# Set-up blocks of a cross-attention reordered among the maxima, and four context tiles normalised by GpSimd

### What does this kernel compute?

```python
xn = layer_norm(x, g1, b1)            # context, 2048 x 128
ln_lat = layer_norm(latents, g2, b2)  # 128 x 128
q = ln_lat @ Wq
kv = jnp.concatenate([xn, ln_lat], axis=1) @ Wkv
k, v = jnp.split(kv, 2, axis=-1)
q, k, v = (to_heads(q), to_heads(k), to_heads(v))
weight = jnp.einsum('bhld,bhnd->bhln', q * scale, k * scale)
weight = jnp.where(full_mask[:, None, None, :], weight, neg)
weight = jax.nn.softmax(weight.astype(jnp.float32), axis=-1).astype(q.dtype)
out = jnp.einsum('bhln,bhnd->bhld', weight, v)
return out.transpose(0, 2, 1, 3).reshape(b, l, heads * dim_head) @ Wout
```

### What does the change do?

The second half of the context (tiles 8 to 15) was normalised half by VectorE (tiles 8 to 11) and half by ScalarE; VectorE's four tiles go to GpSimd, with a semaphore `k_xp` of their own. The statistics are taken in quarters, the last quarter after the first queries. The four "wv" fills move to the maxima 1, 3, 5 and 7; the pairs (0, 2) and (4, 6) of "wvo" fill the score banks that held the transposed keys; the pair (1, 3) becomes a step of the `mx` banks after "mT". The queries of the second pass move from before the scores to between the second and third scores, and VectorE makes their high part in place of ScalarE.

```diff
--- before.py
+++ after.py
@@ -69,11 +69,11 @@
 
 TURNS = ([("ff", 0), ("bias", 0), ("bias", 1), ("w1T", 0), ("bias", 2), ("bias", 3), ("w2T", 0), ("w1T", 1), ("w2T", 1)]
          + [(w, i) for i in range(2, 5) for w in ("w1T", "w2T")])
-BESIDE = {3: [("wk", 3)], 5: [("wv", 0)], 6: [("wv", 1)], 9: [("wvo", 0), ("wvo", 2)], 10: [("wv", 2)],
-          12: [("wv", 3)], 13: [("wvo", 4), ("wvo", 6)]}
-AFTER_MAXIMA = [("wvo", 1), ("wvo", 3)]
+BESIDE = {1: [("wv", 0)], 3: [("wv", 1)], 5: [("wv", 2)], 7: [("wv", 3)], 8: [("wk", 3)], 9: [("wvo", 0), ("wvo", 2)],
+          12: [("wvo", 4), ("wvo", 6)]}
+ON_HELD_BANKS = (0, 2, 4, 6)
 BESIDE_ROWS = [("wvo", 5), ("wvo", 7)]
-SETUP_FILLS = KEY_FILLS[:KEYS_FIRST] + sum(BESIDE.values(), []) + AFTER_MAXIMA + BESIDE_ROWS + [s for s in SETUP_STEPS if s[0] not in QUIET] + TURNS
+SETUP_FILLS = KEY_FILLS[:KEYS_FIRST] + sum(BESIDE.values(), []) + BESIDE_ROWS + [s for s in SETUP_STEPS if s[0] not in QUIET] + TURNS
 assert len(SETUP_SLOTS) <= TILES
 
 
@@ -136,7 +136,8 @@
 HELD_AFTER = {FIRST_MAXIMA[3]: 1, FIRST_MAXIMA[6]: 2}
 
 
-MX_ORDER = LATENT_STEPS + pass_steps(0) + GAP_STEPS
+PAIR_STEPS = [("pair", 0, i) for i in (1, 3)]
+MX_ORDER = LATENT_STEPS + pass_steps(0) + PAIR_STEPS + GAP_STEPS
 for _k in range(NQ):
     for _slot in mx_slots(_k):
         MX_ORDER += _slot
...
@@ -423,11 +424,18 @@
             if i % 2:
                 eng.wait_ge(k_xa, i // 2 + 1)
             else:
-                eng.wait_ge(k_xf, 2 + i // 2)
+                eng.wait_ge((k_xf, k_xp)[i // 2], (2, 1)[i // 2])
 
         def fill_bank(n):
 
+            name, i = SETUP_FILLS[n - 1]
+            if name == "wvo" and i in ON_HELD_BANKS:
+                return held[i // 2 % 2]
             return setup_banks[n % 2]
+
+        def last_fill_in_bank(n):
+
+            return max((m for m in range(1, n) if fill_bank(m) is fill_bank(n)), default=0)
 
         def tl_wait_done(eng, fill):
 
@@ -530,14 +538,30 @@
             def mm(o, l, r, start=True, stop=True):
                 return pe.matmul(o, l, r, start=start, stop=stop)
 
+            def value_outputs(v, g, banks, done):
+
+                tl_wait_done(pe, setup_fill("wv", 2 * g + 1))
+                pe.wait_ge(d_wout, 16)
+                for j in range(4):
+                    c = 4 * g + j
+                    for par in range(2):
+                        r = 64 * par
+                        ins = mm(banks[par][:, P * j:P * j + P], wvT[r:r + 64, c, v, :], wout_sb[r:r + 64, c, :])
+                        if j == 3:
+                            ins.then_inc(done, 1)
+
             def setup(name, i):
                 if name in QUIET or name == "wvo" and i // 2 % 2:
                     return
                 n = setup_fill(name, i)
                 tl = fill_bank(n)
-                before = [m for m in range(1, n) if fill_bank(m) is tl]
+                before = last_fill_in_bank(n)
+                if name == "wvo":
+                    before = max(before, last_fill_in_bank(n + 1))
+                    if i == 0:
+                        pe.wait_ge(k_tl, 2)
                 if before:
-                    tl_wait_done(pe, before[-1])
+                    tl_wait_done(pe, before)
                 if name == "wk" and i < 3:
                     pe.wait_ge((d_first, *d_wk)[i], 16)
                 if name == "wk" and i == 0:
@@ -551,17 +575,8 @@
                         last = mm(tl[:, 256 * j:256 * j + 256], weights[:, P * c:P * c + P],
                                   tt[:, :, :].rearrange("p v d -> p (v d)"))
                 elif name == "wvo":
-                    v, g = i // 4, i % 2
-                    tl_wait_done(pe, setup_fill("wv", 2 * g + 1))
-                    pe.wait_ge(d_wout, 16)
-                    tl_wait_done(pe, n - 1)
-                    for j in range(4):
-                        c = 4 * g + j
-                        for par in range(2):
-                            r = 64 * par
-                            last = mm(fill_bank(n + par)[:, P * j:P * j + P], wvT[r:r + 64, c, v, :], wout_sb[r:r + 64, c, :])
-                            if j == 3 and par == 0:
-                                last.then_inc(tl_full, 1)
+                    value_outputs(i // 4, i % 2, (fill_bank(n), fill_bank(n + 1)), tl_full)
+                    return
                 elif name == "ff":
 
                     pe.wait_ge(d_cols, 16)
@@ -631,6 +646,12 @@
                     mx_wait_done(pe, ("key", 0, i))
                 if name == "y":
                     pe.wait_ge(*((s_oc, k + 1) if k < NQ - 1 else (s_all, i + 1)))
+                if name == "pair":
+                    if i == 1:
+                        mx_start(n)
+                        mx_start(n + 1)
+                        value_outputs(0, 1, (mx, mxb[(n + 1) % MXB]), mx_full)
+                    return
                 if name == "mT":
                     pe.wait_ge(m_nm, k + 1)
                     pe.wait_ge(c_id, 2)
@@ -688,6 +709,8 @@
 
             def scores(n):
                 k, i = place(n)
+                if n == 1:
+                    tl_wait_done(pe, setup_fill("wvo", 6))
                 if n <= HELD:
                     pe.wait_ge(k_tl, n)
                 if n > 2:
@@ -763,15 +786,16 @@
                     held_keys(HELD_AFTER[step])
                 for fill in BESIDE_MAXIMA.get(step, []):
                     setup(*fill)
-            for fill in AFTER_MAXIMA:
-                setup(*fill)
             mx_step(("mT", 0, 0))
-            for step in GAP_STEPS:
+            for step in PAIR_STEPS:
                 mx_step(step)
             for fill in BESIDE_ROWS:
                 setup(*fill)
-            for n in range(1, LEAD + 1):
+            for n in range(1, LEAD):
                 scores(n)
+            for step in GAP_STEPS:
+                mx_step(step)
+            scores(LEAD)
             for n in range(1, TILES + 1):
                 k, i = place(n)
                 if n + LEAD <= TILES:
@@ -1127,7 +1151,10 @@
                     mx_read(act, step)
                     first, end = QUERY_CHUNKS[i]
                     mx_done(act.mul(qT[:, first:end, :].rearrange("p c q -> p (c q)"), mx[:, 0:P * (end - first)], 1.0 / DH ** 0.5), step)
-                elif name == "Q":
+                elif name == "pair":
+                    mx_read(act, step)
+                    mx_done(act.copy(wvo[:, 8 + i // 2:16:2, 0, 0:P], mx[:, :].rearrange("p (j d) -> p j d", j=4)), step)
+                elif name == "Q" and step not in GAP_STEPS:
                     mx_read(act, step)
                     act.copy(Qh[:, k % 2, i:i + 3:2, :, :].rearrange("p j v q -> p v j q"),
                              mx[:, :].rearrange("p (v j q) -> p v j q", v=2, j=2)).then_inc(k_h, 1)
@@ -1201,18 +1228,16 @@
             held_high(0)
             key_part(0)
             setup(*KEY_FILLS[2])
-            held_high(1)
-            key_part(1)
             for step in pass_steps(0)[2:-1]:
                 mx_step(step)
-                if HELD_AFTER.get(step) == 2:
-                    held_high(2)
+                if step in HELD_AFTER:
+                    held_high(HELD_AFTER[step])
+                if HELD_AFTER.get(step) == 1:
+                    key_part(1)
                 for fill in BESIDE_MAXIMA.get(step, []):
                     setup(*fill)
-            for fill in AFTER_MAXIMA:
-                setup(*fill)
             mx_step(("mT", 0, 0))
-            for step in GAP_STEPS:
+            for step in PAIR_STEPS:
                 mx_step(step)
             for n in range(1, LEAD + 1):
                 expo(n)
@@ -1366,8 +1391,8 @@
 
             def key_stats(j):
 
-                dve.wait_ge(d_ctx[j], 16)
-                for t in range(8 * j, 8 * j + 8):
+                dve.wait_ge(d_ctx[j // 2], 16)
+                for t in range(4 * j, 4 * j + 4):
                     ins = dve.bn_stats(stats[:, t, :], xf[:, t, :])
                 link(ins)
 
@@ -1423,8 +1448,11 @@
                     mx_done(dve.tensor_tensor(xTl[:, c], mx[:, 0:c.stop - c.start], xTh[:, c].bitcast(F32),
                                               ALU.subtract), step)
                 elif name == "Q":
+                    qh, ql = (a[:, k % 2, i:i + 3:2, :, :].rearrange("p j v q -> p v j q") for a in (Qh, Ql))
+                    if step in GAP_STEPS:
+                        mx_read(dve, step)
+                        dve.tensor_copy(qh, mx[:, :].rearrange("p (v j q) -> p v j q", v=2, j=2)).then_inc(k_h, 1)
                     dve.wait_ge(k_h, high_count(step))
-                    qh, ql = (a[:, k % 2, i:i + 3:2, :, :].rearrange("p j v q -> p v j q") for a in (Qh, Ql))
                     mx_done(dve.tensor_tensor(ql, mx[:, :].rearrange("p (v j q) -> p v j q", v=2, j=2),
                                               qh.bitcast(F32), ALU.subtract), step)
                 elif name == "max":
@@ -1466,13 +1494,15 @@
                     affine_matrices()
```

(22 more changed lines are left out.)

### What does the profiler show before the change?

One profiled execution on the slowest core, in us unless ns is written; L12 is line 12 of the kernel. 1 busy time (PEld: TensorE's weight loads), 2 busy tenths in 40 slices (PEclk: granted clock), 3 DMA queues, 4 the chain that ended last, 5 costly groups with the idle time before them and its releaser, 6 DMA issues.

```text
span 212.7 us, 3886 instructions; the slowest of 8 cores (210.1 to 212.7 us)
## 1 busy us (share of the span) xinstructions
PE 200.6 (94%) x1301; PEld 149.3 (70%) x1301; DVE 165.9 (78%) x452; ACT 148.3 (70%) x282; POOL 66.8 (31%) x90
## 2 busy tenths in 40 slices
PE   7889979999999999999999999999999989998994
PEld 2556757788788888787888788888765465766542
DVE  2789959668899789899799899889865466677572
ACT  3558647986789879999879889697836284147540
POOL 3245992399830266420365420000010201100300
PEclk9999999999999999999999999999999999979999
DMA  6999856000000000000194000000040000000000
GB/s 111 216 297 233 267 170 197 5 2 0 0 3 0 2 0 3 2 0 0 25 257 140 0 2 0 3 2 0 0 114 0 3 2 0 3 0 3 0 0 6
DMA packets 7234, 10.99 MB, mean 52 GB/s; under 512 B 784, under 2 KB 4656, under 8 KB 7088
## 3 DMA queue, kind: packets, MB, share of 16 engines
q1 hardware_dynamic: 6928, 10.64, 18.9%
q10 hardware_dynamic: 288, 0.11, 0.2%
HBM read 10.72 MB, written 0.03 MB: 51 GB/s over the span
## 4 chain that ended last, share of the span: by engine, by line
PE 80%; DVE 6%; ACT 5%; DMA 4%; issue 3%; SPq 1%; POOL 1%; POOLq 0%; DVEq 0%; ACTq 0%
PE ps_s L531 26%; PE ps_o L531 25%; PE mx L531 20%; PE setup L531 6%; DMA xf<-in_ctx 4%; ACT wvo L1100 1%; PE setup L582 1%; DVE stats L1371 1%; ACT prob L1152 1%; ACT L1177 1%; DVE xf L1385 1%; POOL lrs L1850 1%; PE ps_s L686 0%; ACT arena L1274 0%; DVE junk L1435 0%
## 5 line engine op out<-in xcount | busy, mean ns | idle before, releaser
L1152 ACT ACTIVATE prob<-ps_s,maskb 128x512 f32<-128x512 f32 x68 | 46.9, 689 | 5.8 <-PE ps_s L531 4.9
L1158 ACT CAST probh<-prob 128x512 fp32r<-128x512 f32 x68 | 42.2, 621 | 10.2 <-PE ps_o L531 8.1
L1435 DVE CUSTOM_DVE_ANT_0 junk<-mx,maskrow 128x512 bf16<-128x512 f32 x64 | 41.8, 687 | 7.3 <-PE mx L531 7.2
L454 POOL TENSOR_TENSOR probl<-prob,probh 128x512 fp32r<-128x512 f32 x25 | 32.3, 1294 | 23.2 <-ACT probh L1158 23.2
L454 DVE TENSOR_TENSOR probl<-prob,probh 128x512 fp32r<-128x512 f32 x42 | 31.2, 746 | 2.9 <-ACT probh L1158 2.5
L531 PE MATMUL ps_s<-Ql,xTh 128*128 128x512 f32 x68 | 27.4, 403 | 0.6 <-ACT prob L1152 0.4
L531 PE MATMUL mx<-xTh,Qh 128*128 128x512 f32 (+1 forms) x80 | 26.5, 392 | 0.5 <-DVE mxs L1444 0.3
L531 PE MATMUL ps_s<-Qh,xTl 128*128 128x512 f32 x68 | 26.8, 395 | 0.0
L531 PE MATMUL ps_s<-Qh,xTh 128*128 128x512 f32 x68 | 26.8, 394 | 0.0
L531 PE MATMUL ps_o<-probl,xh 128*128 128x512 f32 x63 | 25.5, 405 | 0.0
L531 PE MATMUL ps_o<-probh,xl 128*128 128x512 f32 x63 | 24.7, 393 | 0.0
(11 more groups left out here) (358 smaller groups left out, 354.1 us busy)
## 6 DMA issues: line engine op xcount, KB each, us to landing
w2q<-in_w SPq DMA_DIRECT2D x1, 1152.0 KB, 14.1
xf<-in_ctx SPq DMA_DIRECT2D x2, 512.0 KB, 7.8
xf<-in_ctxT SPq DMA_DIRECT2D x1, 1024.0 KB, 5.9
wkT<-in_ctx SPq DMA_DIRECT2D x1, 1024.0 KB, 6.9
wsq<-in_squares SPq DMA_DIRECT2D x1, 652.0 KB, 10.5
prob<-in_swiglu_out SPq DMA_DIRECT2D x1, 576.0 KB, 5.7
arena<-in_Wkv SPq DMA_DIRECT2D x1, 512.0 KB, 10.4
arena<-in_Wout SPq DMA_DIRECT2D x1, 512.0 KB, 11.9
```

What stands on the lines that cost most here:

```text
L454: eng.tensor_tensor(probl[:, n % 3, :], prob[:, n % 3, :], probh[:, n % 3, :].bitcast(F32), ALU.subtract).then_inc(s_pl[low_engine(n)], 1)
L1152: act.activation(prob[:, n % 3, :], ps_s[n % 2][:, :], ACT.Exp, bias=maskb[:, i:i + 1]).then_inc(s_exp, 1)
L1158: act.copy(probh[:, n % 3, :], prob[:, n % 3, :]).then_inc(s_ph, 1)
L1435: mx_done(dve.tensor_tensor_reduce(junk[:, MX_NUMBER[step] % MXB, :], mx[:, :], maskrow[:, 512 * c:512 * c + 512], 1.0, -3.0e38, ALU.add, ...
```

### How fast was the old version?

| what | before |
|---|---|
| median of 3 runs | 214.4 us (212.44 to 215.55) |
| the profiled execution | 214.45 us, span of its slowest core 212.7 us |
| TensorE busy | 200.6 us, 94% of the span |
| VectorE busy | 165.9 us, 78% |
| ScalarE busy | 148.3 us, 70% |
| GpSimd busy | 66.8 us, 31% |
| TensorE busy from 25 to 40 us | 4.23, 4.44 and 4.42 us of 5 each |
| TensorE busy from 40 to 70 us | 5.00 us of 5 in each stretch |
| granted clock of TensorE | 0.992 to 1.000 on the eight cores |

### What was expected?

TensorE was taken to bound the kernel. Savings of 0.7 + 1.3 + about half of 1.1, less 0.6, gave 2.0 us off 214.4, so 212.4 us, range 210.3 to 214.6 us.

### What happened to the run time?

Change in run time: +0.67%.

The changed kernel is slower: 214.69 us median (22 runs, 214.05 to 216.21) against 213.43 us (22 runs of the kernel before, beside it). The ratio is 1.0067, with a 95% interval of 1.0051 to 1.0083, or about 1.4 us. Executions in which one die ran several per cent longer at a lower clock, three in all, are left out of every figure.

A forecast was written before the change was run, and what follows sets the result against it.

The forecast's parts named there:

- the step that failed first: Four key tiles normalised on GpSimd: at most 0.46 us each, 1.8 us together, done by 20.6 us, so their transposition hardly waits.
- this way to the other side: GpSimd takes 1 us or more a tile; turned keys, maxima and splits come 2 to 3 us later, kernel about 215.5 us.
- First term: Set-up stage: TensorE's 0.7 us wait for the first normalised tiles goes, with the last four statistics moved behind them.
- Second term: Set-up stage: most of TensorE's 0.8 and 0.5 us waits for evictions ahead of paired value fills goes, 1.3 us.
- Third term: Stretch of maxima, VectorE busy without a break: it loses four normalisations, 1.11 us, of which about half counts.
- The row chain: End of maxima to lowered query rows, about 32.7 to 35.4 us: stays, and shows as a wait of perhaps 0.6 us.
- From 40 us on it never waits: TensorE bounds the kernel from 40 us on, so set-up savings ahead of the first scores reach the end whole.

### Why was the prediction wrong?

The forecast was 212.4 us, 2.0 us faster, and the kernel became about 1.4 us slower, just above the range of 210.3 to 214.6 us. Two things caused the loss, and each is shown by runs that undo it. The four normalisations on GpSimd cost 1.14 us on every core. A wait of 1.75 us that the new order opens ahead of mT let TensorE's clock drop on about half of the cores (90 of 176), at 1.28 us for each. On the slowest core the two are about equally large: its mean span fell by 0.89 us with the normalisations back on VectorE, by 0.91 us with the wait filled, and by 2.14 us with both. Without these two the reordering gains 0.48 us.

| from first key transposition to first value product | us |
|---|---|
| kernel before | 24.84 |
| reordering alone (VectorE normalises, wait filled) | 24.36, or -0.48 |
| with GpSimd's normalisation (wait filled) | 25.50, or +1.14 |
| with the clock drop, on five of eight cores | 26.79, or +1.29 |

The sum for a mean core is -0.48 + 1.14 + 1.28 x 90/176 = +1.31 us, or 1.26 us without the 9 of 216 low clocks that the kernel before has as well. The mean span of a core rose from 210.52 us (27 runs) to 211.79 us (22 runs), by 1.27 us.

- **GpSimd, the step that failed first.** The prediction took a subtraction of two inputs on a 128x128 tile, 0.46 us, as the upper bound of a normalisation on GpSimd, so that four would end at 20.6 us, with VectorE's. A row of the same engine doing another operation was no bound. The operation with two scalars to each row took 0.82 us a tile, 3.25 us for four, and TensorE waited 1.10 us for it where it transposes them. VectorE takes 0.34 us for the same operation, so one takes 2.4 times as long on GpSimd, and four in a row 2.9 times (3.25 us against 1.11). With VectorE put back in the new order the ratio to before fell to 1.0021, and the stretch shrank by 1.14 us (24.36 against 25.50 us, the wait ahead of mT filled in both). With only the move made in the old order, the kernel was 1.0047 of before and the stretch grew by 1.04 us. The prediction named this way to the other side: 1 us or more a tile, 2 to 3 us late, 215.5 us. The mechanism was right there and its condition too strict. The Trainium skill's page "GPSIMD Engine Reference" advises VectorE for elementwise work on a tile in section 4.1, and the trace agrees; it calls operations of one input "roughly line-rate" there, and the measured 2.4 times disagrees for this one, which has one tensor input and two scalars to a row.
- **The clock, which the prediction didn't have.** It priced a wait at what it lasts and no more. In the kernel before a pair of products stood between the last maxima and mT, 1.16 us of work while VectorE read the last maximum and formed the negated maxima. A wait of 0.56 us for an eviction stood ahead of it. The change puts that pair behind mT. TensorE then has nothing to do for 1.75 us, and mT, which hangs on VectorE, gains only 0.27 us by it: it starts 0.23 us behind the start of the negated maxima in place of 0.50. The granted clock then falls to the lower level on some cores, and sixteen matmuls of a pair take up to 2.08 us where they take 1.16. Seven matmuls on zeros in that wait, with all else as in the changed kernel, brought the cores with a low clock from 90 of 176 to 5 of 80, which is about the share that the kernel before has (9 of 216), and the ratio from 1.0067 to 1.0040. Which of the moved pieces opens the wait is read from the timelines; no run moved the pair alone.
- **First term, 0.7 us for the first tiles: mis-sized, about 0.1 us, and given back.** The 0.68 us wait was read on the one profiled core; four others of that execution waited 0.27 us or less. On the profiled core VectorE had waited 0.53 us for the load of the second half, and the four statistics that are left ahead of the first tiles still wait for that load. From the end of the first half's variances to the first transposition it was 3.21 us before and 3.10 us after (medians of eight cores). What now bounds it is the reciprocal root on GpSimd, for which VectorE waits 0.73 us with nothing to do; before, four more statistics filled that time. They still have to be done ahead of the maxima, so the first maximum comes 2.61 us after the first transposition in place of 1.93.
- **Second term, 1.3 us for the evictions: right in size.** With VectorE normalising, the waits for evictions are gone, and from the start of the maxima to the negated maxima it took 14.74 us against 16.03 us, 1.29 us less, with one more split of keys (0.6 us) in it. GpSimd's tiles took it back: 15.88 us in the changed kernel. mT no longer stands behind a pair, which gives another 0.27 us.
- **Third term, half of VectorE's 1.11 us: wrong in sign.** The prediction took VectorE to be busy without a break among the maxima, and had said that the savings don't add up, but added this one all the same. In the kernel before VectorE already stood idle for 2.8 us between the first maximum and the negated maxima, 1.43 us of it in one wait for TensorE, so its own work was not what bounded the stretch throughout. Taking work off it gave nothing, since what it handed over came back late to the engine that fed it. With VectorE normalising in the new order its idle time there was 1.0 us, with GpSimd 3.0 us.
- **The row chain, 0.6 us lost as a wait behind mT: near in size by luck.** No such wait came. TensorE waits 0.24 us for the lowered rows where it waited 0.17 us before, and mT to the first scores stays 2.62 us. What is lost is something else: the queries of the second pass, which had filled that gap, now follow the second scores, and mT to the first values is 0.40 us longer on a core at full clock.
- **"From 40 us on it never waits": read too far.** The rows show that up to 70 us; near the end TensorE does wait (8.65 to 9.04 us busy of the 10 from 190 to 200 us, on the eight cores of the kernel before). It did no harm here, as the mean span of a core rose by about what the stretch lost.

The parts of the reordering are read from the traces: +0.68 before the maxima, -1.29 in them, -0.27 at mT, +0.40 behind it, in sum -0.48. No run took one of these parts alone.

### What carries over to other kernels?

Before work goes to an idle engine, price that very operation on it, and ask when its result is due and who waits. A neighbour's duration is no bound, and the time saved on the busy engine is worth nothing if it is then starved. When filler work is moved, look at what the gap it leaves does: an empty stretch on TensorE can cost again behind it (here 1.28 us behind 1.75 us), and useless matmuls in it can win that back. On eight cores, read a wait on all of them before a term is taken from it, because the arrival of the first loads can shift it from core to core (VectorE waited 0.53 us for the second load on one core of the kernel before and 0.82 us on another, and not at all on five).

### What did the runs show of the hardware?

- An idle stretch of 1.75 us on TensorE, between stretches of work, was followed by a drop of the granted clock on some cores and not on others in the same execution: 5 of 8 and 3 of 8 in two profiles, and by the mean clock 90 of 176 and 39 of 72 core executions. The idle time was the same to 0.01 us on all of them, so its length alone doesn't decide. A wait of 1.10 us at about 21 us, in the changed kernel, was followed by no drop on any core.
- From mT to the first product with values a drop cost 1.27 to 1.34 us on each of the eight cores that had one in the two profiles, though it began at different points of the work.
- Normalising a 128x127 fp32 tile with two scalars to a row took 0.82 us on GpSimd, 0.48 us on ScalarE and 0.34 us on VectorE. How much of the 0.82 us comes of VectorE working beside GpSimd, no run shows; VectorE's maxima took 0.68 to 0.69 us each beside it, as in the kernel before.
